# Two softmax attentions in a fused two-block kernel: the maxima's lead cut from 32 to 28 score tiles, slot 1's way back placed earlier, a small guard rewritten

## The chip, the cores and the metric

One core of a Trainium2 chip runs the whole program. The metric is the device time of one execution in microseconds, the median of several runs. TensorE (PE) runs at one of two clock levels, 1.2 or 2.4 GHz; the profile gives the granted level as a share, 0.50 or 1.00, averaged over a stretch. The other engines are VectorE (DVE), ScalarE (ACT) and GpSimd (POOL); SyncE (SP) issues nearly all DMAs.

## The reference

Eight sequences of 512 tokens with 128 channels pass through two blocks, each with a modulation vector per sequence. All arithmetic is float32.

```python
x = L0_attn_x                                           # (8, 512, 128)
h = _layernorm(x) * (1 + ca) + sa
x = x + ga * _L0_attn_ref(h, ...)                       # 16 heads of 8, rotary, softmax over 512 keys
h = _layernorm(x) * (1 + cb) + sb
x = x + gb * _L0_ffn_ref(h, ...)                        # 8 experts, top 2, and a shared expert
h = _layernorm(x) * (1 + ca) + sa                       # second modulation
x = x + ga * _L1_attn_ref(h, ...)                       # 16 heads of 8, q and k layer-normalised per head
h = _layernorm(x) * (1 + cb) + sb
x = x + gb * _L1_ffn_ref(h, ...)                        # two layers: local attention (8 heads of 64) and a gated MLP
# in a local layer: q = q / clip(norm(q), 1e-12) * qs, the same for k
```

The two attentions named in the title are `_L0_attn_ref` and `_L1_attn_ref`. Each takes `softmax(q k / sqrt(8))` over 512 keys and multiplies it by the values.

## The kernel before

**Turns and slots.** A loop of four turns takes two sequences at a time; they sit in slot 0 and slot 1. A turn runs, in this order, `attention(0)`, `moe()`, `attention(1)` and two local layers. Each engine has its own program, in order, and they meet at semaphores only.

**The softmax attention.** A unit `n` (0 to 7) is four heads of one slot: units 0 to 3 are slot 0, units 4 to 7 slot 1. A unit has 16 score tiles of 128x512, four groups `t` of four. Every score is computed twice. The first time (`score_for_max`, L861, 48 rows deep, bf16 pieces of q and k) the queries lie on partitions and DVE takes each row's maximum (L1577, `mx`). When the 16 maxima of a unit are there, the step `m` transposes them on PE (L792), ACT negates them (L1193), POOL splits them into three bf16 parts (L1752 to L1758) and SP writes them as three more rows under the queries (`maximum_rows`, L643). The second time (`score_minus_max`, L874, 51 rows deep) the score comes out transposed, with the maximum already subtracted, and ACT takes the exponential (L1240). After a group, `weigh_values` (L890) multiplies four tiles of exponentials by the values into PSUM bank 5, which ACT empties once in a unit (L1256).

**The lead of the maxima.** While group (n, t) is exponentiated, the maxima of unit n + 2 at the same t are computed, so the maxima lead by 32 tiles. The first 32 come before the loop: for `attention(0)` in a prologue of its own (PSUM banks 0 to 2 in a ring), for `attention(1)` at the end of `moe()` as 32 steps of kind `a` (PE L785, DVE L1453), which use the two step banks 6 and 7 in turn. In the loop a maximum tile and an exponential tile are issued as pairs on different row groups (rows 0 and 64) of the array.

**Steps.** All smaller work is written into lists of steps by `schedule`. `att[l]` maps a group (n, t) to its steps: the first is issued after the second tile of the group, the rest at its end. `moe[MOE_UNITS + 2]` is the last list of the expert stage. It holds the 32 `a` steps and, among them, `m` of unit 0 and slot 1's "way back" from the experts: `z` (DVE L1563 weighs the gathered expert rows), `co` (PE L831 adds them, DVE L1492), and the layer norm `lc`, `ls`, `lb` (PE L751, L755, L759). The rest of slot 1's way into the second attention follows in the loop: `p` twice (projections to q and k, PE L764, read by ACT L1163 and L1164), `hs` (head norms, PE L772, ACT L1172), `v` (PE L767), `hq` (DVE L1557 and L1387 to L1390), `hr` (PE L714), `hb` twice (PE L779, DVE L1447 and L1449), and the split `s` twice (ACT L1225 and L1228, DVE L1400 and L1402).

**SP's order in `attention(l)`.** Slot 1's pieces are written to DRAM (`parts_out(l, 1)`, L616) after the rows of unit 1 (l = 0) or unit 2 (l = 1). They come back, laid out per unit, with `stack` (L636): unit 4 and the later ones are loaded in the loop over the units, each ahead of that pass's `maximum_rows`. `z` waits for gathers that POOL issues (L1802).

```python
for n in range(NU):
    if 2 + l <= n and n + 2 - l < NU:
        stack(l, n + 2 - l)
    maximum_rows(l, n)
    if n == 1 + l:
        parts_out(l, 1)
```

**The guard.** In a local layer each of 16 items per layer (a 128x512 tile of q or k) passes DVE as: product with sines (L1643), sum of squares per head (L1651, `squared_norms`), guard against zero (L1652, on 128x8), then `rotated` for the item before: sum with POOL's cosine product (L1660, both inputs in SBUF) and reciprocal (L1663). POOL does the cosine product (L1769) and, for keys, the scaling by the reciprocal (L1779). ACT copies and squares (L1301, L1303) and takes the root (L1283).

## Time and profile before

| | us |
|---|---|
| median of 3 runs (range) | 3055.84 (3052.42 to 3070.45) |
| profiled execution, its own time | 3096.2 |
| its span in the trace | 3094.5 |
| PE / DVE / ACT / POOL busy | 2470.3 / 1722.4 / 1704.2 / 546.3 |
| mean granted clock of PE | 0.848 |

The profiled execution is 40 us (1.3%) longer than the median of the timed runs; the span covers all but 1.7 us of it. The trace begins with a short head (about 80 us) that prepares the first turn; four turns of about 755 us follow. In the first turn `attention(0)` runs from 88 to 228 us, `moe()` to 372.8 us, of which the `a` steps take the last 34 us, and `attention(1)` follows to about 490 us. A matmul's duration tells its clock level: a 128x512 float32 pair of passes or a score of 512 columns is shorter at 1.00 than at 0.50.

### The profile page before, as it was taken

How to read it: one execution, taken by the hardware profiler on the slowest of the kernel's cores; microseconds unless marked ns; L12 is line 12 of the kernel's file. 1: busy time of each engine (PE TensorE's matmuls, PEld its weight loads, DVE VectorE, ACT ScalarE, POOL GpSimd, SP SyncE). 2: the span in 40 equal slices, each digit the busy share in tenths (PEclk: the TensorE clock that was granted, in tenths of full speed). 3: DMA queues.
4: the chain of work that ended last, by engine and by line, in shares of the span. 5: the costliest groups of instructions: out<-in, count | busy, mean ns of one | idle time of the engine just before them, and what ended most of it. 6: DMA issues, size and time to landing. Idle time of an engine off the chain costs nothing. (4 is left out here: it accounts for less than half of the span.)

```text
span 3094.5 us, 40220 instructions
## 1 busy us (share of the span) xinstructions
PE 2470.3 (80%) x13102; PEld 1186.1 (38%) x13102; DVE 1722.4 (56%) x3824; ACT 1704.2 (55%) x3827; POOL 546.3 (18%) x699
## 2 busy tenths in 40 slices
PE   2789877878689987777878897878787898787777
PEld 1227412535323732253532462235452255224444
DVE  1754574656383466456547346564746735657473
ACT  0464365766355435666726543576663643577574
POOL 0112102121021211313001121130301122012120
PEclk9789677898887967889878896799997879799898
DMA  5201210000110121000011021000002012100000
GB/s 198 64 26 46 56 42 1 1 1 4 54 42 21 46 56 42 1 1 1 5 54 42 23 72 48 23 1 1 1 8 67 26 50 72 32 12 1 1 1 31
DMA packets 95302, 98.43 MB, mean 32 GB/s; under 512 B 12864, under 2 KB 79680, under 8 KB 94656
## 3 DMA queue, kind: packets, MB, share of 16 engines
q1 hardware_dynamic: 90992, 87.32, 9.5%
q0 software_dynamic: 4096, 8.40, 1.0%
q8 instruction: 118, 1.93, 0.3%
q14 instruction: 96, 0.79, 0.1%
HBM read 52.03 MB, written 42.86 MB: 31 GB/s over the span
## 5 line engine op out<-in xcount | busy, mean ns | idle before, releaser
L1240 ACT ACTIVATE stage_memory<-banks 128x512 f32<-128x512 f32 x1024 | 543.5, 598 | 344.7 <-PE banks L874 341.8
L1577 DVE TENSOR_REDUCE mx<-banks 128x1 f32<-128x512 f32 x896 | 561.0, 684 | 195.1 <-PE banks L861 193.8
L890 PE MATMUL banks<-stage_memory 128*16 128x512 f32 x2048 | 334.4, 732 | 81.6 <-ACT stage_memory L1256 81.2
L874 PE MATMUL banks<-stage_memory 51*128 51x512 bf16 x1024 | 366.8, 452 | 33.0 <-ACT stage_memory L1240 33.0
L861 PE MATMUL banks<-stage_memory 48*128 48x512 bf16 x896 | 343.1, 467 | 47.8 <-DMA stage_memory<-scr_parts 25.2
L1343 ACT ACTIVATE stage_memory<-banks,lm,nrm 128x192 f32<-128x192 f32 (+1 forms) x512 | 249.1, 513 | 0.2
L1743 POOL TENSOR_TENSOR rs<-ve,mhalf 128x4 f32<-128x4 f32 x49 | 49.7, 1016 | 1029.1 <-DVE ve L1416 1027.0
L1769 POOL TENSOR_TENSOR stage_memory<-stage_memory,tab 128x512 f32<-128x512 f32 x128 | 162.7, 1272 | 352.7 <-ACT stage_memory L1301 332.4
L1687 DVE TENSOR_REDUCE lm<-banks 128x4 f32<-128x768 f32 (+1 forms) x128 | 112.5, 879 | 147.9 <-PE banks L1070 147.6
L861 PEld LDWEIGHTS banks<-stage_memory 48*128 48x128 bf16 x896 | 64.7, 98 | 322.7 <-DVE mx L1577 173.9
L1611 DVE TENSOR_TENSOR stage_memory<-stage_memory,banks 128x352 f32<-128x352 f32 (+1 forms) x144 | 78.9, 548 | 160.8 <-PE banks L953 62.0
L1039 PE MATMUL banks<-fw,SH 128*128 128x512 f32 x256 | 143.0, 642 | 20.1 <-DVE SH L1569 17.0
L874 PEld LDWEIGHTS banks<-stage_memory 51*128 51x128 bf16 x1024 | 68.0, 97 | 218.7 <-ACT stage_memory L1240 141.0
L1643 DVE TENSOR_TENSOR stage_memory<-banks,tab 128x512 f32<-128x512 f32 x128 | 85.3, 666 | 102.5 <-ACT stage_memory L1301 102.3
L1752 POOL CAST m<-mneg 16x128 bf16<-16x128 f32 x64 | 17.9, 279 | 697.3 <-issue 476.3
L841 PE MATMUL banks<-G,fw 128*128 128x512 f32 (+1 forms) x192 | 114.4, 695 | 28.9 <-DVE stage_memory L1502 13.2
L1105 PE MATMUL banks<-stage_memory 128*64 128x128 f32 x1024 | 101.0, 297 | 40.3 <-ACT stage_memory L1326 30.8
L1324 ACT ACTIVATE stage_memory<-banks 128x256 f32<-128x256 f32 x96 | 36.9, 385 | 173.3 <-PE banks L1088 170.7
L1086 PE MATMUL banks<-cst,stage_memory 128*128 128x128 f32 x512 | 129.6, 311 | 0.0
L1266 ACT ACTIVATE stage_memory<-banks 128x352 f32<-128x352 f32 (+1 forms) x144 | 69.8, 485 | 108.1 <-PE banks L951 87.6
L1070 PE MATMUL banks<-stage_memory 64*128 64x192 f32 (+1 forms) x1024 | 129.2, 377 | 0.0
L1700 DVE TENSOR_SCALAR stage_memory<-stage_memory,lrec 128x192 f32<-128x192 f32 (+1 forms) x512 | 124.8, 308 | 4.5
(227 smaller groups left out, 4763.3 us busy)
## 6 DMA issues: line engine op xcount, KB each, us to landing
stage_memory<-scr_parts SPq DMA_DIRECT2D x256, 96.0 KB, 2.6
scr_parts<-stage_memory SPq DMA_DIRECT2D x34, 384.0 KB, 2.6
scr_parts<-stage_memory SPq DMA_DIRECT2D x34, 256.0 KB, 2.9
stage_memory<-scr_x SPq DMA_DIRECT2D x24, 256.0 KB, 3.3
mw<-in_moe_w SPq DMA_DIRECT2D x1, 4900.0 KB, 21.4
scr_parts<-stage_memory SPq DMA_DIRECT2D x34, 128.0 KB, 2.8
scr_y<-stage_memory SPq DMA_DIRECT2D x8, 448.0 KB, 3.0
fw<-in_ffn_w SPq DMA_DIRECT2D x1, 3114.0 KB, 27.8
```

The costliest lines, as they stand in the source:

```text
L841: r = mm(o[0:GC[c], :], FW("w1", d)[:, w:w + GC[c]], G[u][:, :], start=True, stop=True)
L861: mm(bank[i % 3][:, :], *score_operands(n, s), start=True, stop=True).then_inc(a_mm, 1)
L874: mm(bank[(3, 4, 6)[v % 3]][:, :], kst[rows_k, n, pair, t * 128:(t + 1) * 128], qst[rows_k, n, pair, :], start=True, stop=True).then_inc(s ...
L890: r = mm(bank[5][32 * hh:32 * hh + 16, :], vaug[u][:, t, GRP * g + hh, :], pt[(v + k) % PTB], start=(t == 0), stop=(t == NT - 1))
L1039: mm(bank[m % 16 % 3][:, :], SH[u][:, t * 128:(t + 1) * 128], FW(n, d), start=True, stop=True).then_inc(f_main, 1)
L1070: r = mm(bank[2 * (w % 2) + par][:, j * 192 + lo:j * 192 + 192], qk[u][p:p + 64, f, t * 128:(t + 1) * 128], qk[u][p:p + 64, 4 + f, t * 128 ...
L1086: r = nc.tensor.transpose(bank[4][:, a:a + 128], pr[w % 3][:, par, j, 128:256], ident)
L1240: fn(pt[v % PTB], bank[(3, 4, 6)[v % 3]][:, :], ACT.Exp, scale=float(DH) ** -0.5) \
L1343: fn(pr[w % 3][:, par, j, 64 + lo:256], bank[2 * (w % 2) + par][:, j * 192 + lo:j * 192 + 192], ACT.Exp, scale=nrm[:, u, 1, t, h:h + 1], b ...
L1577: nc.vector.tensor_reduce(mx[n % 2][:, c:c + 1], bank[i % 3][:, :], axis=AX.X, op=ALU.max).then_inc(a_mx, 1)
L1700: r = ts(p, p, lrec[w % 3][:, par, j:j + 1], None, ALU.mult)
L1769: tt(heads(xt[m % 2]), heads(raw2[m % 2]), tab[:, d, 2 * (n == "k"), t, :].unsqueeze(1).to_broadcast([128, LH, LD]), ALU.mult) \
```

## The change

- `AHEAD = 28`: the prologues hold 28 maximum tiles (16 + 12), and in the loop group (n, t) carries the maxima of the group seven groups later, not eight. The last group that carries maxima is (6, 0), not (5, 3). `m` keeps its place.
- The list at the end of `moe()` has 28 `a` steps. `z` comes after 10 of them (was 18), `co` after 12 (was 20), `lc` after 15 (was 23), `m` of unit 0 after 17 (as before, but now behind `lc`), `ls` after 18, `lb` after 21, and slot 1's two `p` are put into the list, after 25 and 27.
- In `attention(1)` the rest of the way is placed one to two groups earlier: `hs` at (0, 0), `v` and `hq` at (0, 1), `hr` at (0, 2), `hb` at (0, 3) and (1, 0), the two splits at the ends of (0, 3) and (1, 0) (were (1, 1) and (1, 2)).
- SP writes slot 1's pieces after the rows of unit 1 in both attentions.
- The guard is no longer a `tensor_scalar` with max on 128x8. The sum of squares is written beside a constant 1e-24, in pairs, and a `tensor_reduce` with max over the pairs (128x16) writes the result. The constant is set once at the start.

```diff
--- before.py
+++ after.py
@@ -44,6 +44,7 @@
 MR = KR + 3
 HALF = 64
 RING = 8
+AHEAD = 28
 TURN = (2, 3, 0, 1)
 MOE_ORDER = [(kind, u, k) for u in range(SLOTS) for kind, n in (("tile", TILES), ("shared", 3)) for k in range(n)]
 MOE_UNITS = len(MOE_ORDER)
@@ -154,9 +155,8 @@
     att = [{}, {}]
     att[0].update({(0, 0): [("p", 0, 1, 0), ("p", 0, 1, 1)], (0, 1): [("p", 0, 1, 2), ("p", 0, 1, 3)],
                    (0, 2): [("v", 0, 1)]})
-    att[1].update({(0, 0): [("p", 1, 1, 0), ("p", 1, 1, 1)], (0, 1): [("hs", 1)], (0, 2): [("v", 1, 1), ("hq", 1)],
-                   (0, 3): [("hr", 1)], (1, 0): [("hb", 1, 0)], (1, 1): [("hb", 1, 1), ("s", 1, 1, 0)],
-                   (1, 2): [("s", 1, 1, 1)]})
+    att[1].update({(0, 0): [("hs", 1)], (0, 1): [("v", 1, 1), ("hq", 1)], (0, 2): [("hr", 1)],
+                   (0, 3): [("hb", 1, 0), ("s", 1, 1, 0)], (1, 0): [("hb", 1, 1), ("s", 1, 1, 1)]})
 
     def normalised(l, u):
         return [[(k, 2 * l + 1, u)] for k in ("lc", "ls", "lb")]
@@ -178,9 +178,10 @@
     for u in range(SLOTS):
         for q, m in enumerate(((-1, 1, 5, 9), (16, 19, 23, 27))[u]):
             moe.setdefault(m, []).insert(0, ("xt", u, q))
-    first = [("a", 1, k // 16, k % 16) for k in range(32)]
-    moe[MOE_UNITS + 2] = [*first[0:17], ("m", 1, 0), first[17], ("z", 1), *first[18:20], ("co", 1), *first[20:23],
-                          ("lc", 2, 1), *first[23:26], ("ls", 2, 1), *first[26:30], ("lb", 2, 1), *first[30:32]]
+    first = [("a", 1, k // 16, k % 16) for k in range(AHEAD)]
+    moe[MOE_UNITS + 2] = [*first[0:10], ("z", 1), *first[10:12], ("co", 1), *first[12:15], ("lc", 2, 1), *first[15:17],
+                          ("m", 1, 0), first[17], ("ls", 2, 1), *first[18:21], ("lb", 2, 1), *first[21:25], ("p", 1, 1, 0),
+                          *first[25:27], ("p", 1, 1, 1), first[27]]
 
     def feed_forward(d, u):
         return [("wo", d, u)] + [(k, 4 + d, u) for k in ("lc", "ls", "lb")] + \
@@ -310,6 +311,7 @@
         mhalf = sb("mhalf", [128, NT])
         st128 = sb("st128", [128, SLOTS, 128])
         nrm = sb("nrm", [128, SLOTS, 2, NT, LH])
+        sq2 = sb("sq2", [128, 2, LH, 2])
         tab = sb("tab", [128, DEPTH, 4, NT, LD])
 
         ARENA = 20480
@@ -481,6 +483,7 @@
 
                 dve.wait_ge(s_pe0, 14)
                 step(nc.vector.tensor_copy(selb[:, :], selt))
+                step(nc.vector.memset(sq2[:, :, :, :], 1e-24))
                 for d in range(DEPTH):
                     for i, (t, n) in enumerate((("xa", "qs"), ("xb", "qsr"), ("xai", "ks"), ("xbi", "ksr"))):
                         step(nc.vector.tensor_tensor(tab[:, d, i, :, :], K(t).rearrange("p (t e) -> p t e", t=NT),
@@ -572,7 +575,11 @@
 
         def a_count(l, n, s):
 
-            return l * NU * 16 + (n - 2 * l) * 16 + s
+            return l * (NU * 16 - AHEAD) + n * 16 + s
+
+        def ahead_of(n, t):
+
+            return divmod(NT * n + t + AHEAD // GRP, NT)
 
         def program(turn, only_head):
 
@@ -670,7 +677,7 @@
                             if 2 + l <= n and n + 2 - l < NU:
                                 stack(l, n + 2 - l)
                             maximum_rows(l, n)
-                            if n == 1 + l:
+                            if n == 1:
                                 parts_out(l, 1)
 
                     def tokens_out(u):
@@ -785,7 +792,7 @@
                             r = mm(o[:, :], *score_operands(n, s), start=True, stop=True)
                         elif kind == "m":
                             l, n = a
-                            if l and n < 2:
+                            if l and n == 0:
                                 read(pe, "a", l, n, 15)
                             else:
                                 pe.wait_ge(a_mx, a_count(l, n, 16))
@@ -898,7 +905,7 @@
                                 if s in (3, 7, 11):
                                     step(*start[s // 4 + 1])
                             step("m", 0, 0)
-                            for s in range(16):
+                            for s in range(AHEAD - 16):
                                 score_for_max(1, s)
                         else:
                             pe.wait_ge(mo_hd, MOE_UNITS)
@@ -907,12 +914,13 @@
                             pe.wait_ge(step_read[0], bank6_steps["attention", 1])
                         for n in range(NU):
                             for t in range(NT):
+                                later, i = ahead_of(n, t)
                                 for k in range(GRP):
-                                    if n + 2 < NU and k < 2:
-                                        score_for_max(n + 2, t * GRP + k)
+                                    if later < NU and k < 2:
+                                        score_for_max(later, i * GRP + k)
                                     score_minus_max(n, t, k)
-                                    if n + 2 < NU and k >= 2:
-                                        score_for_max(n + 2, t * GRP + k)
+                                    if later < NU and k >= 2:
+                                        score_for_max(later, i * GRP + k)
                                     if k == 1:
                                         for st in att_steps[l].get((n, t), [])[0:1]:
                                             step(*st)
@@ -1584,15 +1592,16 @@
                                 maxima(0, range(s, s + 1))
                                 if s in (3, 7, 11):
                                     step(*start[s // 4 + 1])
-                            maxima(1, range(16))
+                            maxima(1, range(AHEAD - 16))
                         for n in range(NU):
                             for t in range(NT):
-                                if n + 2 < NU:
-                                    maxima(n + 2, range(NT * t, NT * t + 2))
+                                later, i = ahead_of(n, t)
+                                if later < NU:
+                                    maxima(later, range(NT * i, NT * i + 2))
                                 for st in att_steps[l].get((n, t), [])[0:1]:
                                     step(*st)
-                                if n + 2 < NU:
-                                    maxima(n + 2, range(NT * t + 2, NT * t + NT))
+                                if later < NU:
+                                    maxima(later, range(NT * i + 2, NT * i + NT))
                                 for st in att_steps[l].get((n, t), [])[1:]:
                                     step(*st)
 
@@ -1648,8 +1657,8 @@
                             n, t = tile_of(i)
                             dve.wait_ge(f_sq, m + 1)
                             a = nrm[:, u, n == "q", t, :]
-                            link(nc.vector.tensor_reduce(a, by_head(sqr[m % 2]), axis=AX.X, op=ALU.add))
-                            ts(a, a, 1e-24, None, ALU.max).then_inc(f_ss, 1)
+                            link(nc.vector.tensor_reduce(sq2[:, m % 2, :, 0], by_head(sqr[m % 2]), axis=AX.X, op=ALU.add))
+                            nc.vector.tensor_reduce(a, sq2[:, m % 2, :, :], axis=AX.X, op=ALU.max).then_inc(f_ss, 1)
 
                         def rotated(u, i):
 
```

## Rows read from the trace of the kernel before

**Rows 1.** The page, busy time of each engine over the span.

```profile
PE 2470.3 (80%) x13102; PEld 1186.1 (38%) x13102; DVE 1722.4 (56%) x3824; ACT 1704.2 (55%) x3827; POOL 546.3 (18%) x699
```

**Rows 2.** Waits of PE over the span: line, releaser, us in total, times, longest.

```profile
PE banks L861 <- DMA stage_memory<-scr_parts: 25.2, 8, 3.8
```

**Rows 3.** Window: length, busy (instructions) of PE, PEld, DVE, ACT, POOL, PE clock, DMA.

```profile
338.60:372.80 34.20, 26.68 (x63) 9.64 (x64) 23.61 (x37) 3.03 (x5) 9.59 (x13) 0.51 0.23 41
```

**Rows 4.** Timeline, end of attention 0's prologue: start, us, engine, line, tiles, [idle before].

```profile
103.26 10.85 DVE L1577 TENSOR_REDUCE mx<-banks 128x1 f32<-128x512 f32 x18 [1.09 <-PE banks L861]
...
111.99 0.58 PE L874 MATMUL banks<-stage_memory 51*128 51x512 bf16 x1
```

**Rows 5.** DMA bytes from 100 to 112 us, 40 slices of 0.3 us.

```profile
GB/s 0 0 0 0 0 0 0 0 0 0 0 55 0 0 0 0 0 0 0 2 12 9 4 14 0 0 0 0 0 0 0 0 0 0 0 0 0 0 0 0
```

**Rows 6.** Timeline of attention 0's loop, groups (2, 2) and (6, 0), PE.

```profile
160.03 0.39 PE L861 MATMUL banks<-stage_memory 48*128 48x512 bf16 x1
...
162.67 0.39 PE L861 MATMUL banks<-stage_memory 48*128 48x512 bf16 x1
...
196.78 0.60 PE L874 MATMUL banks<-stage_memory 51*128 51x512 bf16 x2
...
199.42 0.60 PE L874 MATMUL banks<-stage_memory 51*128 51x512 bf16 x2
```

**Rows 7.** Timeline of attention 1's prologue, DVE and PE.

```profile
339.01 11.81 DVE L1453 TENSOR_REDUCE mx<-banks 128x1 f32<-128x512 f32 x17 [3.00 <-PE banks L785]
...
360.01 2.07 PE L751 MATMUL banks<-X,cst 128*128 128x512 f32 x2 [0.19 <-DVE mx L1453]
...
362.66 0.69 DVE L1453 TENSOR_REDUCE mx<-banks 128x1 f32<-128x512 f32 x1 [2.10 <-PE banks L785]
...
363.91 1.29 DVE L1453 TENSOR_REDUCE mx<-banks 128x1 f32<-128x512 f32 x2 [0.56 <-PE banks L785]
```

**Rows 8.** POOL's last gather for z, start 344.1, and its landing.

```profile
L1802 POOL DMA_INDIRECT stage_memory<-scr_y,G x1: 951/951/951, 344.1 to 344.1; - x1
...
DMA to landing us min/median/max: 3.2/3.2/3.2
```

**Rows 9.** Timeline of attention 1's first groups, PE, and ACT's table load.

```profile
372.83 0.58 PE L861 MATMUL banks<-stage_memory 48*128 48x512 bf16 x1 [1.09 <-DVE mx L1453]
...
377.14 2.07 PE L764 MATMUL banks<-H,wqc 128*128 128x512 f32 x2 [0.21 <-ACT stage_memory L1164]
```

**Rows 10.** Timeline of the same stretch, ACT.

```profile
384.67 1.28 ACT L1240 ACT_TABLE_LOAD   x1
```

**Rows 11.** Timeline of attention 1, SP: slot 1's pieces out, unit 4 in.

```profile
406.16 4.24 SPq L616 DMA_DIRECT2D scr_parts<-stage_memory  x6
412.55 1.72 SPq L636 DMA_DIRECT2D stage_memory<-scr_parts  x4
```

**Rows 12.** Timeline, PE from the wait for unit 4 to a unit without way-back steps.

```profile
416.41 0.61 PE L861 MATMUL banks<-stage_memory 48*128 48x512 bf16 x1 [3.64 <-DMA stage_memory<-scr_parts]
...
421.30 0.42 PE L861 MATMUL banks<-stage_memory 48*128 48x512 bf16 x1
...
422.82 0.28 PE L792 MATMUL banks<-cst,mx 128*16 128x128 f32 x1
...
434.74 0.39 PE L861 MATMUL banks<-stage_memory 48*128 48x512 bf16 x1
```

**Rows 13.** The guard in all layers (groups by line, shapes apart), DVE.

```profile
L1652 DVE TENSOR_SCALAR nrm<-nrm 128x8 f32<-128x8 f32 x128 | 67.9, 530 | 4.4
```

**Rows 14.** Timeline of one key item in a local layer.

```profile
551.37 1.27 POOL L1769 TENSOR_TENSOR stage_memory<-stage_memory,tab 128x512 f32<-128x512 f32 x1
551.41 1.26 DVE L1652 TENSOR_SCALAR nrm<-nrm 128x8 f32<-128x8 f32 x1
...
552.58 0.68 DVE L1660 TENSOR_TENSOR stage_memory<-stage_memory 128x512 f32<-128x512 f32 x1
...
553.52 1.04 POOL L1779 TENSOR_TENSOR stage_memory<-stage_memory,nrm 128x512 f32<-128x512 f32 x1 [0.88 <-DVE nrm L1663]
```

## The prediction

> **What bounds the kernel.** I read the page first. PE is busy 80% of the span, DVE 56%, ACT 55% [rows 1]; no engine is full, and the engines take turns at being last. So I went to the stages that the change touches: the windows of the stretches, then the timelines, and the list of PE's waits. In both prologues the maxima are a DVE stream: 18 tiles in 10.85 us are 0.603 us each in attention 0 [rows 4], and 17 tiles in 11.81 us are 0.695 us each at the end of the expert stage, where two banks are used in turn [rows 7]. That second prologue takes 34.2 us with DVE busy 23.6 and a clock of 0.51 [rows 3]; the rest of DVE's time goes where PE does a step alone. In the loop the first maximum and exponential tiles start side by side on PE, so a maximum tile costs PE nearly nothing there: a group with maxima and one `ot` step takes 162.67 - 160.03 = 2.64 us, group (6, 0) with the same kind of step and no maxima 199.42 - 196.78 = 2.64 us [rows 6]. The reader is to see in this pair that DVE and PE have room for four more maxima inside the loop. In attention 1 one stall stands out: PE waits 3.64 us for unit 4's stack [rows 12], and the list of waits has 25.2 us in 8 such cases [rows 2]: four are this one, one in each turn, and four are the start of attention 0, which nothing here touches. SP wrote slot 1's pieces from 406.16 on and could ask for unit 4 only at 412.55 [rows 11].
>
> **Lead, attention 0.** Four tiles leave the prologue: 4 x 0.603 = 2.41 us less, if the first exponential tile can start that much earlier. It started at 111.99 [rows 4]; 109.6 is needed. Its rows with the maxima have moved their last bytes before 107.2 (slice 24 of 40) [rows 5], so they don't hold it; landing may be later than the last bytes, and 2.4 us are left for that. The four tiles return as maxima of group (6, 0), at 0 us by [rows 6], at most a DVE stream of 4 x 0.603 that no longer fits; I take 0.2. Sum: -2.2 us a turn (from -2.4 to 0).
>
> **Prologue of attention 1.** Four tiles less: -4 x 0.695 = -2.8 us. `z` now comes after 10 tiles, at 339.01 + 7.0 = 346.0. The last gather starts at 344.1 and lands 3.2 us later, at 347.3 [rows 8]: DVE, which runs in order, stands 1.3 us, and the next maxima and PE's `a` tiles are queued behind it. Before, `z` came 5 us after the landing. The two `p` enter: the same matmul of the same size, `lc`, takes 2.07 us at the lower level and leaves DVE idle 2.10 and then 0.56 us, since ACT reads its bank twice [rows 7]; 2 x 2.66 = +5.3. ACT's table load for the exponentials (1.28 us, the size as in [rows 10]) now stands behind the second `p`'s two reads, where it was covered by the last maxima: +0.6 (0 to 1.3). `m` of unit 0 comes later, but more than ten tiles still lie between it and the first exponential, some 10 us, where attention 0 needed less: nothing. Sum: -2.8 + 1.3 + 5.3 + 0.6 = +4.4 us a turn.
>
> **Loop of attention 1.** The two `p` leave group (0, 0): 2.01 and 2.07 + 0.21 us of PE's order [rows 9], -4.2. `hs` takes that place; its square root costs ACT a table load of 1.28 us back to the exponential [rows 10], which was hidden behind `m` and `weigh_values` at (0, 1) and now stands in (0, 0), where neither runs: +1.2. The splits and `hb` now fall in the same groups, (0, 3) and (1, 0), and DVE waits twice for ACT in each split; PE is slower there for its own work (lower level), so I leave these at the cost they had, 0 (up to +3.2 if each of four waits doubles). Unit 4's stack: the pieces are ready two to three groups earlier and are needed one group later. What now paces SP is the rows of unit 2. `m` of a unit stands at the end of a group t = 1, and the maxima need the next stack four groups on: 434.74 - 422.82 = 11.9 us in a unit without steps [rows 12]. SP takes 2.9 us after `m` to the rows' issue, 1.6 us to issue them, and a stack was there 416.41 - 412.55 = 3.9 us after its issue began [rows 11, 12]: 8.4 us in all. That leaves 3 us, so the stall goes: -3.6. After it PE ran at the lower level, and group (2, 0) took 421.30 - 416.41 = 4.9 us; part of that goes with the idle time: -0.5 (0 to -1.8). The four more maxima: +0.2. Sum: -4.2 + 1.2 - 3.6 - 0.5 + 0.2 = -6.9 us. Moving `parts_out` for slot 1 ahead issues the same six DMAs; behind it in SP's queue stand the rows of unit 2, which have the margin above.
>
> **The guard.** 128 instructions take 67.9 us, 530 ns each [rows 13]; undisturbed ones take about 0.17 us (the shortest of this line), so 46 us are waiting. The trace shows for what: the guard at 551.41 lasts 1.26 us and ends with POOL's product of 551.37 to 552.64, and DVE's next, L1660, starts there at 552.58 [rows 14]. A reduce might not be held up so. But L1660 reads two tensors from SBUF, and in this turn it never runs beside POOL's L1769, it starts when that ends. Then the wait only passes from L1652 to L1660. The cycle in that stretch is POOL 1.27, DVE about 0.6 and 0.2, POOL 1.04, with 0.88 us of POOL idle [rows 14]: the guard isn't in it. Where another operation follows the guard, at the first item of a layer, some 0.5 us may be had; I take -2 us for the whole run (from 0 to -46). The Trainium skill, page "SBUF — State Buffer", section "Who interferes with whom", says that a `tensor_reduce` never contends with GpSimd on trn2, but that a `tensor_tensor` with both inputs in SBUF contends with GpSimd's reads. By that rule, the trace agrees with the second half, and no row shows the first; by both the sum stays as above, by the first alone it would take all 46 us off.
>
> **Sum.** 4 x (-2.2 + 4.4 - 6.9) = -18.8, with the guard -20.8 us, of the profiled execution's 3096.2: -0.67%. The timed median is 1.3% below that execution; the same share of 3055.84 is -20.5: 3035.3, say 3035 us.
>
> **Rivals.**
> - **The guard was the bound** (L1660 runs beside POOL, or DVE's time counts). For it: 46 us of waiting, and ACT waits for L1652. Against it: L1660's starts. Price: the full -46 with the -18.8: 3055.8 - 64 = 2992. Chance 0.10.
> - **Slower: the splits choke DVE.** In (0, 3) and (1, 0) DVE has 8 maxima, four `hb` operations and four operations of the splits, and each split waits twice for ACT, whose queue holds the exponentials. Maxima stand behind it, and PE behind them through the three-bank ring. If that costs 3.2 us more, and takes so long that unit 2's rows and unit 4's stack are late again (the 3.6 us and 0.5 us not saved), a turn has -4.7 + 3.2 + 4.1 = +2.6: 3055.8 + 10 - 2 = 3064. It decides from the point where the pieces are ready more than 3 us after SP could have issued unit 2's rows. Chance 0.12.
> - **The stall stays alone**, as the stack's own reading sets it: -1.1 a turn, 3055.8 - 4 - 2 = 3049. Against it: the issue waited for the write. Chance 0.08.
> - **The clock helps.** If PE is at the higher level from early in loop 1, a `p`-sized step costs half and (2, 0) loses the whole 1.8 us: about -2.5 us more a turn, 3025. The granted level changes every few microseconds there, so this can go either way. Chance 0.15.
>
> **How the numbers follow.** The forecast keeps 0.55, with 3025 to 3046 as its own range. The 80% range reaches over the stall case and the slower one, and to half of the guard's: 3006 to 3066. A measurement of this kernel tells about 1% from no change. Faster by over 1% is below 3025.3: the guard's 0.10, half of the clock's, and a tail of the forecast's, 0.22. Slower by over 1% is above 3086.4, past even the slower rival: 0.06. Within 1%: 0.72.
>
> **What would show it.** First exponential of attention 0 some 2.4 us nearer to its first maximum. The second prologue some 4 us longer, with DVE idle ahead of L1563. No wait for `scr_parts` at unit 4. The new reduce at about 0.2 us and L1660 stretched to over 1 us instead. If L1660 stays at 0.68 us while the local layers get shorter, the guard step is wrong; if the wait at unit 4 is still there, the SP step is; if the second prologue grows by much more than 5 us, the price of `z` is.

## The result, and the profile after

| | before | after |
|---|---|---|
| median of 20 runs each, us | 3068.56 (3051.11 to 3096.91) | 3045.13 (3020.84 to 3064.91) |
| ratio, with 95% interval | | 0.9927 [0.9906, 0.9948] |
| profiled execution, its own time / its span | 3096.2 / 3094.5 | 3064.91 / 3063.3 |
| mean granted clock of PE | 0.848 | 0.850 |

The changed kernel is 0.73% faster: 23 us by the medians. The two spans differ by 31.2 us; that pair is looked at here, with the kernels of the experiments beside it. Both profiled executions lie at the upper end of what their kernel takes, so their difference is that of two long executions.

The page's busy times after the change, which answer to [rows 1]:

```profile
PE 2454.2 (80%) x13102; PEld 1190.2 (39%) x13102; DVE 1711.7 (56%) x3825; ACT 1704.0 (56%) x3827; POOL 540.9 (18%) x699
```

The work is the same but for one `memset`; PE's 16 us and DVE's 11 us less are durations (clock, and waits inside an instruction). So the gain has to be looked for in what stood between the instructions. For that I cut each turn into stages, by the starts of named instructions in the trace, and took the mean of the four turns: prologue 0 from the first maximum to the first exponential tile, loop 0 to the last product with the values, experts to the first `a` tile, prologue 1 to the first exponential tile, units 0 and 1, units 2 to 7, and local layer 0. Local layer 1 and the head of the trace are left out: between before and after they differ by 1.5 us over the run.

| us a turn | prologue 0 | loop 0 | experts | prologue 1 | units 0, 1 | units 2 to 7 | local layer 0 |
|---|---|---|---|---|---|---|---|
| before | 23.6 | 119.4 | 113.7 | 33.8 | 42.9 | 90.5 | 137.6 |
| after | 21.1 | 119.0 | 114.7 | 36.3 | 37.2 | 89.1 | 135.7 |
| difference | -2.5 | -0.4 | +1.0 | +2.5 | -5.7 | -1.4 | -1.9 |

Unrounded, the differences make -32.8 us in four turns, of which the head and local layer 1 give 1.5 back: the 31.2 of the spans. A wide stage whose code is the same in two kernels differs by up to 4 us a turn between their profiles (loop 0 takes 117.7 to 121.6 us in the nine kernels with a lead of 28, the experts 111.8 to 115.5 in all); that is how far a single cell of the wide stages can be trusted, and the -0.4, +1.0 and -1.4 above are within it. Prologue 0 repeats to 0.1 us.

Line numbers moved: in the changed kernel the maxima are L868 (PE) and L1585 (DVE), the exponential tile L881, the `a` steps L792 and L1461, `m` L799, `z` L1571, SP's pieces L623, stack L643, rows L650, the guard L1661, the sum with the cosine product L1669 and POOL's cosine product L1778.

**Prologue 0.** Timeline of its end, DVE and then PE, answering to [rows 4] (the first maximum tile started 0.6 us later in this trace, at 88.9 against 88.3):

```profile
103.83 8.46 DVE L1585 TENSOR_REDUCE mx<-banks 128x1 f32<-128x512 f32 x14 [1.09 <-PE banks L868]
...
110.06 0.58 PE L881 MATMUL banks<-stage_memory 51*128 51x512 bf16 x1
```

The last run of maxima has 14 tiles where it had 18: 10.85 - 8.46 = 2.39 us. The exponentials follow at once; their rows were there.

**Prologue 1.** Timeline of DVE, `z` and the end of the list, answering to [rows 7, 8]:

```profile
354.90 1.23 DVE L1571 TENSOR_TENSOR stage_memory<-stage_memory,G 128x1024 f32<-128x1024 f32 x1 [1.03 <-DMA stage_memory<-scr_y,G]
...
377.15 0.69 DVE L1461 TENSOR_REDUCE mx<-banks 128x1 f32<-128x512 f32 x1 [1.91 <-PE banks L792]
378.40 0.69 DVE L1461 TENSOR_REDUCE mx<-banks 128x1 f32<-128x512 f32 x1 [0.56 <-PE banks L792]
380.94 0.69 DVE L1461 TENSOR_REDUCE mx<-banks 128x1 f32<-128x512 f32 x1 [1.85 <-PE banks L792]
```

`z` stands 1.03 us for its gather. The first `p` leaves DVE idle for 1.91 us and then 0.56, nearly as `lc` did in [rows 7]; the second, after which only one tile is left, for 1.85.

How long this stage takes also depends on the clock level that PE has in it, and that differs from turn to turn. These are turns of five kernels (the experiments below) in which PE stayed at the lower level nearly all the time. The columns are start and end, length, busy time of PE, PEld, DVE, ACT and POOL, then PE's granted clock, DMA share, GB/s. In order: before; the lead alone; lead and guard with the list of the changed kernel but the `p` in the loop; after; the way back alone.

```profile
338.60:373.00 34.40, 26.85 (x65) 9.81 (x67) 23.81 (x37) 3.23 (x5) 9.59 (x13) 0.51 0.23 41
1079.40:1110.40 31.00, 24.54 (x60) 9.32 (x61) 21.16 (x33) 2.28 (x5) 9.39 (x12) 0.51 0.22 43
342.50:374.70 32.20, 25.39 (x60) 9.41 (x60) 21.13 (x33) 3.45 (x5) 8.63 (x13) 0.50 0.23 45
1089.50:1126.40 36.90, 29.37 (x65) 10.44 (x67) 21.39 (x33) 4.88 (x9) 8.34 (x13) 0.50 0.19 38
347.30:387.30 40.00, 31.62 (x69) 10.84 (x71) 24.06 (x37) 5.62 (x9) 8.58 (x13) 0.50 0.19 36
```

So at the same level the four tiles are worth -3.4 us, the early `z` +1.2 and the two `p` +4.7: +2.5 in all. With 32 tiles the whole way back costs +5.6.

**Unit 4's stack.** The list of PE's waits, answering to [rows 2], and SP's timeline, to [rows 11]:

```profile
PE banks L868 <- DMA stage_memory<-scr_parts: 12.8, 4, 3.6
```

```profile
404.09 7.12 SPq L623 DMA_DIRECT2D scr_parts<-stage_memory  x6
413.26 1.58 SPq L650 DMA_DIRECT2D stage_memory<-m  x3
414.89 1.79 SPq L643 DMA_DIRECT2D stage_memory<-scr_parts  x4
```

25.2 us in 8 became 12.8 in 4: the four at attention 0 are left. The pieces go out before the rows of unit 2, and the stack's issue follows the rows directly.

**The guard.** Groups by line of the changed kernel, answering to [rows 13]:

```profile
L1669 DVE TENSOR_TENSOR stage_memory<-stage_memory 128x512 f32<-128x512 f32 x128 | 123.9, 968 | 1.1 <-POOL stage_memory L1778 1.1
...
L1661 DVE TENSOR_REDUCE nrm<-sq 128x8 f32<-128x16 f32 x128 | 21.7, 170 | 4.4
```

One item of a local layer in its timeline, answering to [rows 14]:

```profile
518.59 0.17 DVE L1661 TENSOR_REDUCE nrm<-sq 128x8 f32<-128x16 f32 x1
518.67 1.37 DVE L1669 TENSOR_TENSOR stage_memory<-stage_memory 128x512 f32<-128x512 f32 x1
```

POOL's product runs from 518.22 to 519.49 us here; the small reduce beside it lasts 0.17 us, and the sum behind it 1.37. The guard's 67.9 us became 21.7, and the sum, 0.68 us in [rows 14], lasts 0.97 on the mean. Before, it took 87.5 us in all: DVE got 46.2 us from the one and gave 36.4 back in the other.

### The profile page after: what moved, and what is told of

It is laid out like the page before. It is cut to its first block and busy times, and to the rows that moved or that the text cites. A ratio compares the mean times of both kernels' runs of the same rounds, so it can differ in the third digit from the quotient of the medians.

```text
span 3063.3 us, 40221 instructions
## 1 busy us (share of the span) xinstructions
PE 2454.2 (80%) x13102; PEld 1190.2 (39%) x13102; DVE 1711.7 (56%) x3825; ACT 1704.0 (56%) x3827; POOL 540.9 (18%) x699
## 5 line engine op out<-in xcount | busy, mean ns | idle before, releaser
L1248 ACT ACTIVATE stage_memory<-banks 128x512 f32<-128x512 f32 x1024 | 540.9, 599 | 309.4 <-PE banks L881 307.6
L1585 DVE TENSOR_REDUCE mx<-banks 128x1 f32<-128x512 f32 x912 | 570.1, 682 | 169.3 <-PE banks L868 167.8
L881 PE MATMUL banks<-stage_memory 51*128 51x512 bf16 x1024 | 369.1, 453 | 43.1 <-ACT stage_memory L1248 43.0
L897 PE MATMUL banks<-stage_memory 128*16 128x512 f32 x2048 | 326.9, 717 | 80.0 <-ACT stage_memory L1264 79.8
L868 PE MATMUL banks<-stage_memory 48*128 48x512 bf16 x912 | 344.1, 460 | 32.9 <-DVE mx L1585 15.4
L1778 POOL TENSOR_TENSOR stage_memory<-stage_memory,tab 128x512 f32<-128x512 f32 x128 | 162.7, 1272 | 349.6 <-ACT stage_memory L1309 325.6
L1696 DVE TENSOR_REDUCE lm<-banks 128x4 f32<-128x768 f32 (+1 forms) x128 | 112.5, 879 | 149.5 <-PE banks L1078 149.0
L868 PEld LDWEIGHTS banks<-stage_memory 48*128 48x128 bf16 x912 | 67.1, 98 | 302.8 <-DVE mx L1585 175.4
L881 PEld LDWEIGHTS banks<-stage_memory 51*128 51x128 bf16 x1024 | 70.1, 98 | 221.4 <-ACT stage_memory L1248 156.4
L1047 PE MATMUL banks<-fw,SH 128*128 128x512 f32 x256 | 138.3, 623 | 20.8 <-DVE SH L1577 17.7
L848 PE MATMUL banks<-G,fw 128*128 128x512 f32 (+1 forms) x192 | 113.1, 689 | 28.5 <-DVE stage_memory L1510 13.5
L1309 ACT ACTIVATE stage_memory<-banks 128x512 f32<-128x512 f32 x128 | 76.2, 595 | 92.7 <-PE banks L1047 92.2
## 6 DMA issues: line engine op xcount, KB each, us to landing
mw<-in_moe_w SPq DMA_DIRECT2D x1, 4900.0 KB, 21.7
```

Source lines behind the costliest of these rows:

```text
L848: r = mm(o[0:GC[c], :], FW("w1", d)[:, w:w + GC[c]], G[u][:, :], start=True, stop=True)
L868: mm(bank[i % 3][:, :], *score_operands(n, s), start=True, stop=True).then_inc(a_mm, 1)
L881: mm(bank[(3, 4, 6)[v % 3]][:, :], kst[rows_k, n, pair, t * 128:(t + 1) * 128], qst[rows_k, n, pair, :], start=True, stop=True).then_inc(s ...
L897: r = mm(bank[5][32 * hh:32 * hh + 16, :], vaug[u][:, t, GRP * g + hh, :], pt[(v + k) % PTB], start=(t == 0), stop=(t == NT - 1))
L1047: mm(bank[m % 16 % 3][:, :], SH[u][:, t * 128:(t + 1) * 128], FW(n, d), start=True, stop=True).then_inc(f_main, 1)
L1248: fn(pt[v % PTB], bank[(3, 4, 6)[v % 3]][:, :], ACT.Exp, scale=float(DH) ** -0.5) \
```

## The experiments

All ratios are against the kernel before, run beside it on the same chip, with the 95% interval. The rows come from several chips.

| kernel | median, us | ratio |
|---|---|---|
| before + guard | 3051.32 | 0.9931 [0.9899, 0.9962] |
| after without the guard | 3055.34 | 0.9958 [0.9936, 0.9980] |
| before + lead of 28 | 3033.13 | 0.9897 [0.9853, 0.9941] |
| before + way back and SP | 3077.65 | 1.0018 [0.9989, 1.0047] |
| before + lead + guard | 3028.90 | 0.9888 [0.9847, 0.9929] |
| the same, list of after without the `p` | 3029.59 | 0.9876 [0.9839, 0.9914] |
| after, SP's order as before | 3069.02 | 1.0012 [0.9987, 1.0036] |
| after, `z` two tiles later | 3037.87 | 0.9905 [0.9866, 0.9944] |
| after + wasted PE work in (0, 0) | 3058.26 | 0.9964 [0.9928, 1.0000] |
| after, in the loop one group later | 3060.03 | 0.9955 [0.9933, 0.9976] |
| lead of 24 (+ guard) | 3104.82 | 1.0124 [1.0074, 1.0175] |

Their stages, the mean of four turns, measured as above:

| us a turn | prologue 0 | loop 0 | experts | prologue 1 | units 0, 1 | units 2 to 7 | local layer 0 |
|---|---|---|---|---|---|---|---|
| before + guard | 23.6 | 117.8 | 115.5 | 33.1 | 42.3 | 86.9 | 134.8 |
| after - guard | 21.1 | 121.6 | 111.8 | 35.7 | 37.1 | 86.2 | 137.1 |
| lead | 21.1 | 120.2 | 112.5 | 29.6 | 37.9 | 87.8 | 137.2 |
| way back + SP | 23.6 | 118.1 | 113.5 | 39.3 | 37.3 | 87.4 | 137.3 |
| lead + guard | 21.1 | 121.1 | 112.9 | 29.0 | 37.1 | 87.0 | 135.2 |
| same, `p` in loop | 21.1 | 121.1 | 114.2 | 32.0 | 37.1 | 85.2 | 134.3 |
| SP as before | 21.1 | 120.5 | 114.5 | 36.4 | 37.2 | 91.0 | 135.7 |
| `z` later | 21.1 | 117.7 | 112.9 | 35.1 | 37.5 | 86.1 | 136.2 |
| wasted work | 21.1 | 119.2 | 112.4 | 35.3 | 40.5 | 87.1 | 135.3 |
| one group later | 21.1 | 118.5 | 113.7 | 36.5 | 35.2 | 91.3 | 135.7 |
| lead of 24 | 19.2 | 127.4 | 114.5 | 28.6 | 41.2 | 98.6 | 134.8 |

### The three parts, one by one

The guard put into the kernel before, and taken out of the changed one:

```diff
-    link(nc.vector.tensor_reduce(a, by_head(sqr[m % 2]), axis=AX.X, op=ALU.add))
-    ts(a, a, 1e-24, None, ALU.max).then_inc(f_ss, 1)
+    link(nc.vector.tensor_reduce(sq2[:, m % 2, :, 0], by_head(sqr[m % 2]), axis=AX.X, op=ALU.add))
+    nc.vector.tensor_reduce(a, sq2[:, m % 2, :, :], axis=AX.X, op=ALU.max).then_inc(f_ss, 1)
```

> The kernel before with the new guard alone. Theory (the wait for GpSimd passes from the guard to the sum of two SBUF tensors behind it): the guard falls from 68 to about 22 us in all, the sum behind it rises by some 36 us, and the time changes by -2 to -8 us (0.9975 to 0.9993), all of it at the first item of a layer. Rival (the guard's waiting was the bound of the local layers): about -46 us, ratio 0.985.

> The changed kernel with the old guard. Theory: the lead and the way back carry the gain, -18 us against the kernel before (ratio 0.994). Rival (the guard was the bound): about +23 us from the changed kernel, ratio 1.0.

Groups by line of the kernel before with the guard alone:

```profile
L1662 DVE TENSOR_TENSOR stage_memory<-stage_memory 128x512 f32<-128x512 f32 x128 | 123.5, 965 | 1.1 <-POOL stage_memory L1771 1.1
```

The exchange is the guard's own, and local layer 0 is 2.8 us a turn shorter with it (1.4 between the changed kernel without and with it, 2.0 between the lead alone and lead and guard): some 6 to 11 us in a run. This stage tells the two guards apart in every kernel: 137.1 to 137.6 us in the four with the old one, 134.3 to 136.2 in the nine with the new one. By time it is 0.69% here, 0.31% between the changed kernel without and with it, and 0.09% on top of the lead; the mean, 0.36%, is 11 us. The 0.69% is more than either the expectation or local layer 0 has (even the interval's upper end, 0.38%, is 12 us), and the rest of it isn't explained. Another operation than the sum follows the guard at the first item of the layer: the last scaling of the attention's result, for which PE waits. PE's timeline shows that place in the changed kernel:

```profile
511.76 0.63 PE L809 MATMUL banks<-cst,SQ 128*128 128x128 f32 x4 [0.70 <-DVE SQ L1469]
```

PE's list of waits has 7.1 us in 4 for this one before and 2.8 in 4 after: 1.1 us in each turn of the 1.4 to 2.8. Where the rest comes from wasn't looked for.

The lead alone, at before's way back and SP's order (list cut to 28, of which only the new lines are shown):

```diff
+AHEAD = 28
+    moe[MOE_UNITS + 2] = [*first[0:17], ("m", 1, 0), first[17], ("z", 1), *first[18:20], ("co", 1), *first[20:22],
+                          ("lc", 2, 1), *first[22:24], ("ls", 2, 1), *first[24:27], ("lb", 2, 1), first[27]]
```

> The lead alone: 28 tiles in both attentions, everything of slot 1's way back, SP's order and the guard as before. Theory: prologue 0 shorter by 2.4 to 2.5 us and prologue 1 by 2.8 us a turn, the loops longer by about 0.2 us each, the wait for unit 4 changed by about one group at most (3.6 us falls to 1.2 or less, since unit 4 is first wanted one group later): -5 to -7 us a turn, ratio 0.991 to 0.9935. Rival (the gain is the way back's, and maxima put into the loop cost there what they save in the prologue): ratio 0.998 to 1.0.

The way back with SP's order alone, at a lead of 32:

```diff
-    att[1].update({(0, 0): [("p", 1, 1, 0), ("p", 1, 1, 1)], (0, 1): [("hs", 1)], (0, 2): [("v", 1, 1), ("hq", 1)],
...
+    att[1].update({(0, 0): [("hs", 1)], (0, 1): [("v", 1, 1), ("hq", 1)], (0, 2): [("hr", 1)],
+                   (0, 3): [("hb", 1, 0), ("s", 1, 1, 0)], (1, 0): [("hb", 1, 1), ("s", 1, 1, 1)]})
...
+                          *first[25:27], ("p", 1, 1, 1), *first[27:32]]
...
-                            if n == 1 + l:
+                            if n == 1:
```

> The way back and SP's order alone, with 32 tiles and the old guard. Theory: prologue 1 longer by about 5.5 to 7 us a turn (two projections, the wait for the gathers), loop 1 shorter by 6.5 to 7.5 us (two projections less, no wait for unit 4): between -2 and +1 us a turn, ratio 0.9975 to 1.001. Rival (the way back carries the gain): ratio 0.993 to 0.995.

By its median the lead alone is faster than all three together, though the intervals overlap, and faster than the expectation had it; the way back alone is within the measurement of nothing. In the stages: the way back shortens units 0 and 1 by 5.6 us and lengthens prologue 1 by 5.5. The lead shortens prologue 1 by 4.2 and units 0 and 1 by 5.0. Together units 0 and 1 get no shorter than with either, but prologue 1 pays in full (29.0 with lead and guard, 36.3 after: +7.3). At the same clock level it is 3.4 us less for the lead, and 5.9 more for the way back on top of it (31.0 to 36.9); the rest of 4.2 and 7.3 is PE's level, which is higher in the short prologue (0.56 to 0.64 in the turns of lead and guard, 0.50 to 0.56 after).

### Why units 0 and 1 gain only once

The lead with the guard, and the same with the list's order of the changed kernel, its two `p` still at (0, 0):

```diff
+    moe[MOE_UNITS + 2] = [*first[0:10], ("z", 1), *first[10:12], ("co", 1), *first[12:15], ("lc", 2, 1), *first[15:17],
+                          ("m", 1, 0), first[17], ("ls", 2, 1), *first[18:21], ("lb", 2, 1), *first[21:28]]
```

> The lead of 28 and the new guard, with the way back, slot 1's list and SP's order of the kernel before. Theory (lead and guard carry the gain, the earlier way back costs what it gives): ratio 0.983 to 0.990, faster than the changed kernel by 0.3 to 0.8%. Rival (the earlier way back is needed beside the lead): ratio 0.992 to 0.995, as the changed kernel.

> As the changed kernel, but the two projections of slot 1 stand in the loop at (0, 0) again, and with them the rest of slot 1's way and SP's write at their old places; z stays after 10 tiles. Theory (the projections cost the prologue 2.5 us each and the loop gives back less): prologue 1 is shorter than the changed kernel's by 4.5 to 5.5 us a turn, loop 1 longer by 1 to 4.5 us, the time -0.1 to -0.5% against the changed kernel. Rival (the loop gives back all): same as the changed kernel. The wait for the gathers ahead of z stays at about 1 us a turn in both.

Both take 37.1 us for units 0 and 1 with the `p` in them; the changed kernel takes 37.2 without. The windows of the first 20 us of that loop tell why (columns as above). Before, turns 1 and 4:

```profile
373.00:393.00 20.00, 17.79 (x77) 6.91 (x76) 10.44 (x20) 13.28 (x24) 1.39 (x4) 0.64 0.01 1
2646.70:2666.70 20.00, 16.61 (x91) 5.67 (x92) 12.32 (x22) 14.63 (x27) 1.39 (x4) 0.84 0.01 1
```

After:

```profile
382.00:402.00 20.00, 18.19 (x91) 7.86 (x90) 13.69 (x26) 13.89 (x24) 1.39 (x4) 0.67 0.00 1
```

Lead and guard:

```profile
374.00:394.00 20.00, 16.56 (x91) 5.61 (x92) 12.50 (x23) 15.64 (x27) 1.39 (x4) 0.84 0.01 1
```

The kernel before had 0.64 in three turns and 0.84 in the fourth, and units 0 and 1 took 43.6 and 40.6 us; less the stall for unit 4, 3.6 and 3.2 us, that is 40.0 and 37.4: the level is worth some 2.6 us. Lead and guard has 0.84 in all four turns, the list of the changed kernel with the `p` in the loop too, the lead alone in three; in its fourth (0.58) units 0 and 1 take 39.8 us, against 37.0 to 37.4 in the others, again 2.6. The guard alone has 0.58 to 0.84, and its turns at either end are 2.2 us apart without the stall; all kernels with the way back moved have 0.59 to 0.68 in all turns. So the sums are: at the lower level 40.0 without the stall, and without the `p` 37.2. At 0.84 it is 37.1 with the `p`. Moving the way back earns 2.8 us and loses the level's 2.6.

What differs between the two cases is when PE first gets the higher level in this loop. Windows of 6 us, before (turn 1, then turn 4), and then after:

```profile
379.00:385.00 6.00, 5.79 (x26) 3.84 (x25) 1.99 (x4) 3.99 (x7) 0.00 (x0) 0.50 0.00 0
385.00:391.00 6.00, 5.88 (x37) 1.61 (x36) 3.95 (x7) 5.10 (x10) 1.39 (x4) 0.81 0.01 1
```

```profile
2646.70:2652.70 6.00, 5.54 (x16) 1.18 (x15) 2.87 (x5) 3.91 (x9) 0.00 (x0) 0.70 0.01 3
2652.70:2658.70 6.00, 4.87 (x35) 2.66 (x36) 3.86 (x7) 5.86 (x10) 0.25 (x1) 1.00 0.00 0
```

```profile
388.00:394.00 6.00, 5.33 (x23) 2.25 (x22) 3.24 (x6) 4.33 (x9) 0.28 (x1) 0.50 0.00 0
394.00:400.00 6.00, 5.54 (x45) 1.33 (x37) 5.84 (x12) 4.18 (x9) 1.11 (x3) 0.89 0.01 2
```

In the traces the level first rises 3.4 to 3.8 us after the loop's first exponential tile in the turns with 0.84, and 12.7 to 14.5 us after it in the turns of these kernels with 0.64 to 0.68.

Two ideas for why the level stays low were tried. The first: with the `p` gone PE is too little at work when loop 1 begins. Two wasted products of a `p`'s size, their results overwritten, were put ahead of `hs`:

```diff
+                            if u == 1:
+                                for i in range(2):
+                                    mm(o[:, :], wqc[:, i, :], Hh[u][:, :], start=True, stop=True)
```

> The changed kernel with the PE work of the two projections put back into group (0, 0) of attention 1 as waste: the same two products again, written ahead of hs into the bank that hs then overwrites; nothing reads them. 2 x 2.07 us of PE a turn at the lower clock level. Theory (the loop gave nothing back for the projections because PE stays at the lower level longer without them): the first two units of loop 1 take 37 to 38.5 us as in the changed kernel (37.2 to 37.3), the granted clock of its first 20 us rises from 0.67 towards 0.8, and the time stays within 0.15%. Rival (PE's order sets these units, and the clock is a bystander): 37.3 + 4.1 = 41.4 us, +16 us in all, +0.5% against the changed kernel.

```profile
375.60:395.60 20.00, 18.77 (x78) 8.49 (x77) 10.30 (x20) 11.35 (x20) 1.40 (x4) 0.59 0.01 1
```

PE is busier, the level lower, and units 0 and 1 are 3.3 us longer: near the rival's 41.4. The level first rises 16.5 us after the first exponential tile, later than in the changed kernel by about what the added products take. The second idea: `hs`, 8 products of only 16 columns in two passes each, right at the start holds the level down. The loop's way back was put one group later, with SP's order as before:

```diff
-    att[1].update({(0, 0): [("hs", 1)], (0, 1): [("v", 1, 1), ("hq", 1)], (0, 2): [("hr", 1)],
-                   (0, 3): [("hb", 1, 0), ("s", 1, 1, 0)], (1, 0): [("hb", 1, 1), ("s", 1, 1, 1)]})
+    att[1].update({(0, 1): [("hs", 1)], (0, 2): [("v", 1, 1), ("hq", 1)], (0, 3): [("hr", 1)],
+                   (1, 0): [("hb", 1, 0), ("s", 1, 1, 0)], (1, 1): [("hb", 1, 1), ("s", 1, 1, 1)]})
```

> The changed kernel with hs at (0, 1) instead of (0, 0), and v, hq, hr, hb and the splits one group later with it, SP's write behind the rows of unit 2 again; the two projections stay ahead of the loop. Theory (hs, a stream of narrow products in the loop's first group, is what keeps PE at the lower level there): the granted clock of the first 20 us rises from 0.67 to 0.8 or more, and the first two units take 34 to 36 us, less a wait of up to 3 us for unit 4's stack. Rival (the place of hs doesn't matter to the clock): 0.65 to 0.70 and 36 to 38 us plus the wait; time within 0.3% of the changed kernel. In both prologue 1 stays at 35 to 37 us.

```profile
379.10:399.10 20.00, 18.20 (x98) 8.04 (x101) 13.49 (x25) 14.35 (x26) 1.39 (x4) 0.68 0.01 1
```

The level stays, as the rival had it. Units 0 and 1 are 2.0 us shorter all the same (35.2, where the theory stood): the way back costs 2 us more when it starts in the loop's first group than one group later. Which of its steps makes that, and whether it is ACT's table load for `hs`, as the prediction had it (+1.2), wasn't taken apart. The kernel as a whole gains nothing by it, since unit 4 waits again (below). Both ideas fell; why the kernels with the `p` in the loop and a lead of 28 get the higher level there in 11 of 12 turns is open.

### What removes unit 4's stall

The changed kernel with SP's order of before (`if n == 1 + l`):

> The changed kernel with SP's write of slot 1's pieces back behind the rows of unit 2. Theory A (SP's place alone keeps unit 4's stack late): the write is issued some 4 us before unit 4 is wanted, PE waits 3 to 4 us for it in each turn, +12 to +16 us against the changed kernel. Theory B (the lead gives unit 4 a group more and the early split the rest): a wait of less than 1 us a turn.

SP's timeline, and PE's at unit 4's first maximum:

```profile
413.31 1.57 SPq L650 DMA_DIRECT2D stage_memory<-m  x3
414.92 3.90 SPq L623 DMA_DIRECT2D scr_parts<-stage_memory  x6
420.97 1.72 SPq L643 DMA_DIRECT2D stage_memory<-scr_parts  x4
```

```profile
424.88 0.39 PE L868 MATMUL banks<-stage_memory 48*128 48x512 bf16 x1 [2.93 <-DMA stage_memory<-scr_parts]
```

The same place in the kernel with the lead alone, SP and then PE:

```profile
401.48 1.57 SPq L648 DMA_DIRECT2D stage_memory<-m  x3
403.09 4.26 SPq L621 DMA_DIRECT2D scr_parts<-stage_memory  x6
409.48 1.72 SPq L641 DMA_DIRECT2D stage_memory<-scr_parts  x4
```

```profile
413.42 0.39 PE L866 MATMUL banks<-stage_memory 48*128 48x512 bf16 x1 [0.35 <-DMA stage_memory<-scr_parts]
```

From the rows' issue to PE it is the same chain in both: 424.88 - 413.31 = 11.6 us and 413.42 - 401.48 = 11.9, and before it was 416.41 - (406.16 - 1.6) = 11.9 by [rows 11, 12]. With the lead alone the stall is 0.35 us instead of 3.64, because the maxima of unit 4 are wanted one group later. With the way back moved and SP as before it is back at 2.93. The rows don't come later by the move itself: they leave 413.31 - 382.06 = 31.3 us after the loop's first exponential here and 401.48 - 372.99 = 28.5 with the lead alone, but that turn ran at 0.84. In the fourth turn of the lead alone, at 0.58, it is 2613.33 - 2582.04 = 31.3 too, and the wait is 0.45 us:

```profile
2613.33 1.57 SPq L648 DMA_DIRECT2D stage_memory<-m  x3
2625.37 0.39 PE L866 MATMUL banks<-stage_memory 48*128 48x512 bf16 x1 [0.45 <-DMA stage_memory<-scr_parts]
```

What changes is how soon PE gets from unit 2's `m` to its wait for unit 4. That `m` starts at 410.86 with SP as before, and PE is at the wait 11.1 us later (424.88 - 2.93 = 421.95). In the fourth turn of the lead alone it starts at 2610.65, and PE is there 14.3 us later (2624.92). The steps moved ahead of `m` have left the groups behind it empty. With a lead of 32 the way back and SP's move together also remove the stall (the list of waits has 10.6 us in 4). So the lead suffices; SP's move is needed to make good what moving the way back does. By time the kernel with SP as before is 0.85% (some 26 us) slower than the changed one by the ratios, and its profile 12 us longer; four waits of 2.9 us are 12, and the rest isn't explained.

### The price of the early `z`, and the least lead

The changed kernel with `z` two tiles later:

```diff
-    moe[MOE_UNITS + 2] = [*first[0:10], ("z", 1), *first[10:12], ("co", 1), *first[12:15], ("lc", 2, 1), *first[15:17],
+    moe[MOE_UNITS + 2] = [*first[0:12], ("z", 1), *first[12:13], ("co", 1), *first[13:15], ("lc", 2, 1), *first[15:17],
```

> The changed kernel with z two tiles later (after 12 of 28) and co after 13, all else as it is. Theory (z waits 1.0 us for the gathers, a pure loss): DVE's wait for the gathers is gone, prologue 1 is shorter by 0.5 to 1.0 us a turn, -2 to -4 us in all, less than a measurement shows. Rival (the wait hides other work): prologue 1 unchanged.

DVE's timeline, `z`:

```profile
351.25 1.22 DVE L1571 TENSOR_TENSOR stage_memory<-stage_memory,G 128x1024 f32<-128x1024 f32 x1
```

The wait is gone (4.4 us in 4 in the changed kernel's list of waits), and prologue 1 is 1.2 us a turn shorter, a little more than expected. By time the kernel isn't to be told from the changed one.

The kernel with lead and guard at a lead of 24 (of its list only the new lines are shown):

```diff
-AHEAD = 28
+AHEAD = 24
+    moe[MOE_UNITS + 2] = [*first[0:17], ("m", 1, 0), first[17], ("z", 1), first[18], ("co", 1), *first[19:21],
+                          ("lc", 2, 1), first[21], ("ls", 2, 1), first[22], ("lb", 2, 1), first[23]]
```

> As the kernel with lead and guard alone, with a lead of 24 tiles (16 and 8 before the loop). Theory: each prologue is 2.4 to 2.8 us shorter again, but the transpose of a unit's maxima now stands in the very group in which DVE takes the last four of them, and PE waits 1 to 2 us for DVE in each of 14 units of a turn: +14 to +28 us a turn less 5, ratio 1.0 to 1.02 against the kernel before. Rival (DVE keeps up, and less lead is only gain): another -0.6%.

PE's waits at `m`, first the lead of 24, then the changed kernel:

```profile
PE banks L799 <- DVE mx L1585: 92.2, 60, 2.7
```

```profile
PE banks L799 <- DVE mx L1585: 5.1, 4, 1.3
```

Another 1.9 us a turn go in prologue 0, but only 0.4 in prologue 1 against lead and guard (1.3 in turns at the same level, 28.8 and 30.1; 2.4 to 2.8 were expected), which isn't explained. `m` at the end of group t = 1 now needs a maximum that was taken in the same group, so all 56 `m` in the loops wait, 1.6 us each; the other 4 waits, in prologue 0, every kernel has. Against lead and guard, from which it differs by the lead and the list cut to it, loop 0 takes 6.3 us more a turn and loop 1 15.7. At 28 the last maximum is a group old. That is the least lead, by whole groups, at which `m` can keep its place without this wait.

## Why the prediction was right, and where its steps were not

**The time** came out at 0.73% less, against 0.67%: the forecast's own case. In microseconds, 3045 is the upper edge of its range, since the kernel before took 3068.56 us in the median of 20 runs and not 3055.84. That the two ratios lie so close is partly luck: the profiled pair has 31 us between them where the sum had 20.8, and several terms were off in ways that partly cancel.

**Lead, attention 0:** -2.2 predicted, -2.5 measured, in every turn of every kernel with a lead of 28. The doubt about the rows was idle.

**Prologue 1:** +4.4 predicted, +2.5 measured, and at the same clock level the terms can be told apart. The early `z` was right: +1.2 for 1.3 (its wait averages 0.9 to 1.2 us a turn in the kernels that have it, the longest is 1.5). The two `p` with ACT's table load were priced too high: +5.9 predicted, +4.7 measured, the same as 36.9 - 32.2. The table load of +0.6 has no place in this stage, since it ends with PE's first exponential tile, which doesn't wait for ACT. The second `p` has 1.85 us of idle DVE and not 2.66, since only one tile stands behind it. The lead's term was priced too low: the four tiles were counted as DVE's stream, 0.695 each, -2.8, and gave -3.4. In the list's tail no stream runs: PE's `a` tiles and its steps take turns through two banks, and a tile costs 0.85 us, more than its reduce. That the way back's +7.2 met the +7.3 between the means of the stage tables is luck, as 1.4 us of those are the clock level.

**Loop 1:** -6.9 predicted, -5.7 in units 0 and 1 and -1.4 behind them. In turns at the same low level it is 43.6 - 37.2 = 6.4 us, and the predicted terms for the same stretch (-4.2, +1.2, -3.6, +0.2) add up to -6.4. The -0.5 for group (2, 0) was too small: from its first exponential tile to the next group's it takes 2.65 us where it took 4.8, of which the groups behind it give a part back. Two of the step's reasons fell short. "Unit 4's stack: the pieces are ready two to three groups earlier and are needed one group later" put the stall's end down to both together; the second alone does it, and the first, without SP's move, brings it back. And "the clock helps" was a rival with a chance of 0.15 for the whole change, where it should have been asked of each part: the lead alone had it, and with the way back moved no turn has. Both failings have the same form: the prediction summed the parts on the one state of before, and never asked what each part would be worth when the others were there.

**The guard:** the mechanism is as told, down to the instruction that inherits the wait (0.68 to 1.37 us beside POOL's 1.27). The term "I take -2 us for the whole run" was too small: 6 to 11 us by local layer 0. A row for part of it was in before's list of waits, PE 7.1 us in 4 (L802) for the operation behind the first item's guard, and the prediction didn't read it. The rule of the Trainium skill, page "SBUF — State Buffer", section "Who interferes with whom", that a `tensor_reduce` doesn't contend with GpSimd and a `tensor_tensor` with two SBUF inputs does: by that rule, the trace agrees, now with both halves (128 small reduces at 0.17 us on the mean, also beside POOL's product, and 128 sums at 0.97).

**The rivals.** The guard wasn't the bound (-6 to -11 us, not -46). The splits didn't choke DVE: units 0 and 1 are 37.2 us, and unit 4's stack came in time. The stall didn't stay, in the kernel as changed.

**What the change is worth in parts:** the lead and the guard without the way back run at 0.9888 and 0.9876, the whole at 0.9927. These two kernels are faster than the one before by 1.1% and 1.2%, and by their medians, measured beside other executions of the kernel before, than the one after by 16 us; that the way back and SP's move cost some 0.4% to 0.5% on top is less sure, since the intervals overlap a little.

## What to carry to other kernels

Price each part of a change alone and on top of the others: two edits that remove the same wait earn it once, and the second still pays its price. Where a step is moved ahead of a loop, look at what the loop does with its place (here the moved way back earned 2.8 us inside the loop and cost 5.6 to 5.9 us in front of it, at the same clock level). A wait inside an instruction that is taken away from one operation can turn up in the next one, if the same other engine holds that up too (here the sum of two SBUF tensors beside POOL's product); count only the places where another operation follows. Compare stages of two kernels only in turns with the same granted clock: in prologue 1 the means gave -4.2 and +7.3 us where turns at the same level gave -3.4 and +5.9.

## What the runs showed of the hardware

The amount of PE's work didn't tell the granted clock at the start of loop 1, and neither did its order alone. In the first 20 us of loop 1 the same tiles and steps ran at 0.64 in three turns and at 0.84 in the fourth of one execution (PE busy 17.79 and 16.61 us), a lead shorter by four tiles gave 0.84 in 11 of 12 turns, and added PE work (18.77 us busy of 20) gave 0.59. The level first rose 3.4 to 3.8 us after the first exponential tile in the one case, 12.7 to 14.5 us in the other and 16.5 us with the added work. Busy time doesn't tell the level here: at the lower level the same products last longer and fill it. What decides it no run here shows.
